# A mixture-of-experts kernel on one core: Pool's third and fourth weight gathers wait for the first group's products

## Chip, cores, metric

One core of a Trainium2 chip runs the whole program. The metric is device time in microseconds of one execution; smaller is better. The engines named below are TensorE (PE, and PEld for its weight loads), VectorE (DVE), ScalarE (ACT), GpSimd (POOL) and SyncE (SP).

## What is computed

Input `x` is 32 x 64 x 256. A cumulative sum of its positive part turns it into a very sparse train of spikes, a router picks two of eight experts for each token, and each expert is a two-layer network 256 to 1024 to 256. The result is added to `x`. Cut to what matters:

```python
c = cond[:, None, :] + cumsum(relu(x) * 0.001, axis=1)
spikes = (floor(c) - shifted floor(c)) / 0.001
probs = softmax(spikes_flat @ router_w.T)
top_v, top_i = top_k(probs, 2)
for k in range(2):
    expert_in = rows of spikes sent to each expert, up to its capacity
    h = gelu(einsum('ech,ehf->ecf', expert_in, w1))
    y = einsum('ecf,efh->ech', h, w2)
    out += y[token's slot] * gate
return x + out
```

A token with no spike adds nothing, and a token with spikes needs only those rows of `w1` that belong to its spiking channels. `w1` is (8, 256, 1024) and `w2` is (8, 1024, 256), both float32.

## The kernel before, in words

The first 23 us find the spikes: `x` is loaded, summed on PE, compared, compacted into 256 token slots, and routed. What follows is a second half that works on the four pairs of experts d = 0 to 3 (experts 2d and 2d+1), which the code also calls groups.

For each pair, DVE makes an index of the rows of `w1` that are wanted (`make_index`, L1086 to L1090, semaphore `indexed`). POOL then issues an indirect DMA that gathers these rows, up to 128 rows of 1024 floats, into `w1_got[:, d, :]` (`gather`, L515 to L521; the profile writes the tile as `w_got`). It first waits for `cleared` (ACT has zeroed that part of the tile) and `indexed`; the landing raises `w1_in[d]`. The four gathers stand one behind the other on POOL, and behind them two gathers of rows of `x` (L529, tile `x_rows`), which are wanted for the last addition, and at the very end two scatters to the output (L537).

PE then does for each pair `hidden(d)` (L707 to L723, matmuls of L719: `w1_got` against a 0/1 matrix `ev_pair` that sums rows into tokens) and `project(d)` (L725 to L741, matmuls of L739: the activated hidden layer against `w2_sb`), and `combine(d)` (L743 to L757), which brings the result back to token slots. PE's order is written out by hand (L759 to L776):

```python
for d in range(D):
    make_map(d)
    keep_warm(WARM[d])
hidden(0); project(0); take_pairs(); hidden(1); hidden(2); project(1)
combine(0); hidden(3); project(2); combine(1); project(3); combine(2); combine(3)
```

`hidden(0)` writes its eight products in three parts; each last one of `FIRST_PARTS = (3, 5, 7)` raises `h_first` by one (L721), and ACT's `first_gelu` (L877 to L885, activations of L882) waits for each of them in turn. So `h_first` reaches 3 when all products of the first pair are done. `hidden(d)` waits for `w1_in[d]`. `project(d)` waits for `w2_in[2 * d]` before its first matmul and for `w2_in[2 * d + 1]` before its second (L737).

SP issues the plain loads, in one queue: `x`, then the eight 1 MB pieces of `w2` (L400, tile `w_sb` in the profile), and then one 2 MB copy of `x` to the output (L403, semaphore `copied`). The last three pieces of `w2` (experts 5, 6 and 7) and the copy stand behind a wait for all four gathers:

```python
for e in range(E):
    if e == E - 3:
        for d in range(D):
            sp.wait_ge(w1_in[d], 16)
    sp.dma_start(w2_sb[:, e, :, :], w2[e]...).then_inc(w2_in[e], 16)
...
sp.dma_start(out_tiles, x_sb[:, :, :]).then_inc(copied, 16)
```

The output ends with POOL's two scatters of L537. They add nothing themselves: DVE has put `x` plus the network's result into `ffn_out` (L1193, `out_set`), and the scatter overwrites the rows of the active tokens. So POOL waits for `copied` (L534) and then for `out_set`.

The functions that the diff touches:

Of the kernel before, what the change touches and what calls it, by code (L numbers as in the profile page):

```python
# [25 lines left out]
def adaln_ffn_kernel(nc, x, cond, router_w, w1, w2, out):  # L26
# [26 lines left out]
    FIRST_PARTS = (3, 5, 7)  # L53
# [12 lines left out]
    with ExitStack() as ctx:  # L66
# [6 lines left out]
        def sem(name):  # L73
            return ctx.enter_context(nc.semaphore(name))
# [243 lines left out]
        h_first = sem("h_first")  # L318
# [105 lines left out]
        def _(pool):  # L424
# [90 lines left out]
            def gather(d):  # L515
                pool.wait_ge(cleared, d + 1)
                pool.wait_ge(indexed, d + 1)
                g.indirect_dma_start(  # L518
                    out=w1_got[:, d, :], out_offset=None, in_=w1_rows[:, :],
                    in_offset=bass.IndirectOffsetOnAxis(ap=w1_index[:, d:d + 1], axis=0),  # L520
                    bounds_check=E * H - 1, oob_is_err=False, compute_op=ALU.bypass).then_inc(w1_in[d], 16)  # L521

            for d in range(D):
                gather(d)
# [783 lines left out]
```

## Time and profile before

| | us |
|---|---|
| median of three timed runs | 62.3 (61.98 to 62.65) |
| the profiled execution's own time | 61.57 |
| its span, first to last instruction | 59.8 |
| PE busy in the span | 51.1 (86%) |
| DVE busy | 34.3 (57%) |
| ACT busy | 27.5 (46%) |
| POOL busy | 21.2 (36%) |

The span is 1.77 us shorter than the time of the same execution; what lies around it is not in the trace. Times in the rows below count from the start of the span. A row of the timeline is a run of like instructions on one engine; a row of the chain is a stretch of the path that ended last.

### The profile page before, as it was taken

To read this page: it belongs to the slowest core of one execution; us is meant where nothing else is said; L and a number is where in the kernel's file an instruction comes from. 1 tells how busy PE (TensorE), PEld (TensorE's weight loads), DVE (VectorE), ACT (ScalarE), POOL (GpSimd) and SP (SyncE) were. 2 spreads that over 40 slices of the span, in tenths; PEclk is the share of its full clock that TensorE was granted. 3 is DMA by queue.
4 is the path that set the end of the run, shared out by engine and by line. 5 is a ranking of instruction groups with operands and counts; after the bars stand their busy time and mean duration, and the time that the engine had idled before them with its cause. 6 is when DMAs were issued, how large, how long until landed. Compare 5 with 4: busy or idle time off the path is not lost.

```text
span 59.8 us, 1187 instructions
## 1 busy us (share of the span) xinstructions
PE 51.1 (86%) x388; PEld 31.0 (52%) x388; DVE 34.3 (57%) x152; ACT 27.5 (46%) x47; POOL 21.2 (36%) x64
## 2 busy tenths in 40 slices
PE   2999999999987899979999999999999999991000
PEld 1324466673532443333976699765986576560000
DVE  3399999966779767999897084940600052035000
ACT  0499899862557891470170027700699720000000
POOL 5799997583021800647776000000000000002730
PEclk9999999999999999999999999999999999999995
DMA  0499999999999999225888329999999998000220
GB/s 0 106 326 304 360 343 356 360 348 346 349 334 347 347 349 351 75 63 162 277 241 324 143 54 295 347 290 377 350 345 375 394 370 317 22 0 0 80 74 11
DMA packets 13545, 14.82 MB, mean 248 GB/s; under 512 B 648, under 2 KB 13040, under 8 KB 13536
## 3 DMA queue, kind: packets, MB, share of 16 engines
q1 hardware_dynamic: 12608, 12.62, 65.2%
q0 software_dynamic: 816, 2.01, 10.4%
q10 hardware_dynamic: 112, 0.07, 0.5%
q8 instruction: 5, 0.08, 0.5%
q14 instruction: 4, 0.03, 0.2%
HBM read 13.08 MB, written 2.36 MB: 258 GB/s over the span
## 4 chain that ended last, share of the span: by engine, by line
PE 68%; DVE 12%; DMA 5%; issue 4%; POOL 3%; ACTq 1%; POOLq 0%; DVEq 0%
PE bank L739 24%; PE bank L719 13%; PE bank L549 8%; DMA router_rows<-in_L_ffn_router_w_dram 5%; POOL out_dram L537 3%; PE bank L570 3%; PE bank L580 3%; PE bank L577 3%; DVE ev_lane L1083 2%; PE bank L755 2%; PE bank L589 2%; PE bank L560 2%; ACTq L826 1%; PE bank L685 1%; PE bank L756 1%
## 5 line engine op out<-in xcount | busy, mean ns | idle before, releaser
L549 PE MATMUL bank<-ones_b 128*128 128x512 bf16 x49 | 14.0, 413 | 1.1 <-POOL ones_b L427 1.1
L739 PE MATMUL bank<-w_sb,spare_sb 128*64 128x256 f32 x128 | 14.7, 382 | 0.0
L739 PEld LDWEIGHTS bank<-w_sb,spare_sb 128*64 128x64 f32 x128 | 8.8, 137 | 4.5
L537 POOL DMA_INDIRECT out_dram<-floors,out_index x2 | 2.0, 1016 | 22.7 <-DVE floors L1193 22.3
L719 PE MATMUL bank<-ev_pair,w_got 128*128 128x128 f32 x64 | 7.8, 278 | 0.0
L719 PEld LDWEIGHTS bank<-ev_pair,w_got 128*128 128x128 f32 x64 | 7.4, 192 | 0.5 <-DMA w_got<-in_L_ffn_w_dram,w_index 0.5
L1100 DVE TENSOR_SCALAR rate<-bank,pair_gate 128x256 f32<-128x256 f32 x4 | 1.9, 484 | 9.5 <-PE bank L739 9.5
L549 PEld LDWEIGHTS bank<-ones_b 128*128 128x128 bf16 x49 | 4.2, 103 | 5.2 <-issue 1.9
L518 POOL DMA_INDIRECT w_got<-in_L_ffn_w_dram,w_index x4 | 4.1, 1019 | 5.2 <-DVE w_index L1089 4.6
L892 ACT ACTIVATE spare_sb<-bank 128x512 f32<-128x512 f32 x6 | 3.5, 592 | 5.1 <-PE bank L719 5.1
L993 DVE SCALAR_TENSOR_TENSOR x_lo<-x_sb,x_hi 128x512 fp32r<-128x512 f32 x7 | 4.6, 692 | 0.1
L841 ACT ACTIVATE x_hi<-x_sb 128x512 fp32r<-128x512 f32 x7 | 4.3, 629 | 0.3
L830 ACT COPY w_got<-zero 128x1024 f32<-128x1024 f32 x4 | 4.1, 1039 | 0.0
L924 ACT ACTIVATE x_over<-x_sb,x_bound 128x4096 bf16<-128x4096 f32 x1 | 3.7, 3706 | 0.0
L577 PE MATMUL bank<-x_hi,cum_r 128*128 128x512 f32 x7 | 3.3, 478 | 0.0
L919 ACT CAST y_hi<-rate 128x256 fp32r<-128x256 f32 x3 | 1.2, 402 | 4.6 <-DVE rate L1100 4.6
L570 PE MATMUL bank<-theta,spread 96*128 96x256 bf16 x16 | 3.1, 278 | 0.0
L1083 DVE TENSOR_SCALAR ev_lane<-slot,event_at 128x128 bf16<-128x128 bf16 x16 | 3.1, 248 | 0.0
L1002 DVE TENSOR_SCALAR floors<-bank 128x512 bf16<-128x512 f32 x4 | 2.7, 686 | 0.6 <-PE bank L570 0.6
L848 ACT ACTIVATE floors<-bank,above 128x512 bf16<-128x512 f32 x4 | 2.7, 681 | 0.5 <-PE bank L570 0.5
L580 PE MATMUL bank<-x_lo,cum_r 128*128 128x512 f32 x7 | 2.9, 408 | 0.0
L882 ACT ACTIVATE spare_sb<-bank 128x256 f32<-128x256 f32 (+1 forms) x3 | 1.3, 453 | 3.3 <-PE bank L719 3.2
(221 smaller groups left out, 80.5 us busy)
## 6 DMA issues: line engine op xcount, KB each, us to landing
w_sb<-in_L_ffn_w_dram SPq DMA_DIRECT2D x8, 1024.0 KB, 10.6
x_sb<-in_x_dram SPq DMA_DIRECT2D x8, 256.0 KB, 4.5
out_dram<-x_sb SPq DMA_DIRECT2D x1, 2048.0 KB, 14.5
cond<-in_cond_dram ACTq DMA_DIRECT2D x2, 32.0 KB, 2.2
w_got<-in_L_ffn_w_dram,w_index POOLq DMA_INDIRECT x4, 5.0
cond<-in_cond_dram SPq DMA_DIRECT2D x1, 32.0 KB, 1.9
x_rows<-in_x_dram,out_index POOLq DMA_INDIRECT x2, 3.5
out_dram<-floors,out_index POOLq DMA_INDIRECT x2, 2.8
```

Source lines behind the costliest of these rows:

```text
L518: g.indirect_dma_start(out=w1_got[:, d, :], out_offset=None, in_=w1_rows[:, :], in_offset=bass.IndirectOffsetOnAxis(ap=w1_index[:, d:d + 1 ...
L537: g.indirect_dma_start(out=out_rows[:, :], out_offset=bass.IndirectOffsetOnAxis(ap=out_index[:, t:t + 1], axis=0), in_=ffn_out[:, t, :], i ...
L549: nc.tensor.matmul(bank[2][:, 0:4 * P], ones_b[:, :], ones_b[:, :].unsqueeze(1).to_broadcast([P, 4, P]), start=True, stop=True)
L570: mm = nc.tensor.matmul(CUM[g % 4][:, i * H:(i + 1) * H], spread[:, BPT * j:BPT * (j + 1), :].rearrange("k b t -> k (b t)"), theta3[:, :], ...
L577: nc.tensor.matmul(CUM[g % 4][:, 0:GW], cum_r[:, :], x_hi[:, g % RING, :, :].rearrange("p j c -> p (j c)"), start=True, stop=False)
L580: nc.tensor.matmul(CUM[g % 4][:, 0:GW], cum_r[:, :], x_lo[:, g % RING, :, :].rearrange("p j c -> p (j c)"), start=False, stop=False)
L719: mm = nc.tensor.matmul(to, w1_got[:, d, f * P:(f + 1) * P], ev_pair[:, d, :], start=True, stop=True)
L739: mm = nc.tensor.matmul(Y[d % 2][at, :], hT[:, d % 2, f, at], w2_sb[:, 2 * d + side, f, :], start=(f == 0), stop=(f == FC - 1))
L830: nc.scalar.copy(w1_got[:, d, :], zero1[:, 0:1].to_broadcast([P, FFN])).then_inc(cleared, 1)
L841: nc.scalar.activation((x_hi[:, g % RING, :, :] if g else x_whole).rearrange("p j c -> p (j c)"), x_sb[:, 2 * g:2 * g + 2, :].rearrange("p ...
L993: v.scalar_tensor_tensor(x_lo[:, g % RING, :, :].rearrange("p j c -> p (j c)"), x_sb[:, 2 * g:2 * g + 2, :].rearrange("p j c -> p (j c)"), ...
L1083: ins = v.tensor_scalar(ev_lane[:, t, e, :], slot1[:, 0:EVENTS], event_at[:, t, e:e + 1], None, ALU.is_equal)
```

## The change

Inside `gather`, one more wait for d = 2. The wait stands on POOL, so that the gather of d = 3 and all that POOL issues later stand behind it too.

```diff
             def gather(d):
                 pool.wait_ge(cleared, d + 1)
                 pool.wait_ge(indexed, d + 1)
+                if d == 2:
+                    pool.wait_ge(h_first, len(FIRST_PARTS))
                 g.indirect_dma_start(
```

No instruction moves to another place on any engine. POOL's program of the changed kernel, from the last work ahead of the gathers to the end (lines below the edit are two higher than before; `w_got` is `w1_got`, and what an instruction waits for stands in brackets):

```order
L512 TENSOR_SCALAR ev_info<-info 128x16 [waits info_set]
L520 DMA w_got<-in_L_ffn_w_dram,w_index 128x1024 [waits indexed,cleared] x2
L520 DMA w_got<-in_L_ffn_w_dram,w_index 128x1024 [waits h_first,indexed,cleared]
L520 DMA w_got<-in_L_ffn_w_dram,w_index 128x1024 [waits indexed,cleared]
L531 DMA x_rows<-in_x_dram,out_index 128x256 [waits index_set,rows_clear,far_in]
L531 DMA x_rows<-in_x_dram,out_index 128x256
L539 DMA out_dram<-floors,out_index 2048x256 [waits out_set,copied]
L539 DMA out_dram<-floors,out_index 2048x256 [waits out_set]
```

Before, the four gathers waited for `indexed` and `cleared` alone; now the third has `h_first` too, and the fourth gather and both gathers of `x_rows` come after it.

SP's program, the same in both kernels, from the loads of `x` to the read of the verdict that comes after the copy (`w_sb` is `w2_sb`):

```order
L395 DMA x_sb<-in_x_dram 128x2x256 x8
L400 DMA w_sb<-in_L_ffn_w_dram 128x8x256 x5
L400 DMA w_sb<-in_L_ffn_w_dram 128x8x256 [waits w1_in2,w1_in3,w1_in1,w1_in0]
L400 DMA w_sb<-in_L_ffn_w_dram 128x8x256 x2
L403 DMA out_dram<-x_sb 128x16x256 [waits x_in4,x_in5,x_in3,x_in6,x_in2,x_in7,x_in1,x_in0]
L406 TENSOR_LOAD verdict [waits verdict_set,copied]
```

Nothing moved here; the sixth piece of `w2` waits for the landing of all four gathers, and two more pieces and the copy are queued behind it.

## Rows read from the trace of the kernel before

**Rows 1.** Chain that ended last, from 27 us on: start us, us, what.

```profile
27.21 1.32 PE bank L549 x6
28.53 0.00 issue
28.53 2.05 PE bank L719 x16
30.59 3.60 PE bank L739 x32
...
34.42 3.77 PE bank L719 x32
...
42.47 1.78 PE bank L719 x16
44.26 3.60 PE bank L739 x32
...
48.53 3.60 PE bank L739 x32
...
53.59 0.44 DVE floors L1193
...
54.93 1.03 POOL out_dram L537
```

**Rows 2.** Waits of PEld, 28.4 to 53.6 us: waited for, us in total, times, longest.

```profile
PEld bank L755 <- issue: 1.2, 3, 0.4
PEld bank L719 <- DMA w_got<-in_L_ffn_w_dram,w_index: 0.5, 1, 0.5
```

**Rows 3.** Timeline, gathers on POOL: start us, us, what [idle before <- releaser].

```profile
24.45 1.10 POOL L518 DMA_INDIRECT w_got<-in_L_ffn_w_dram,w_index  x1 [3.82 <-DVE w_index L1089]
26.37 0.99 POOL L518 DMA_INDIRECT w_got<-in_L_ffn_w_dram,w_index  x1 [0.82 <-DVE w_index L1089]
27.67 0.99 POOL L518 DMA_INDIRECT w_got<-in_L_ffn_w_dram,w_index  x1 [0.31 <-issue]
28.96 0.99 POOL L518 DMA_INDIRECT w_got<-in_L_ffn_w_dram,w_index  x1 [0.30 <-issue]
31.57 1.01 POOL L529 DMA_INDIRECT x_rows<-in_x_dram,out_index  x1 [0.30 <-issue]
```

**Rows 4.** Line L518 in three windows: first gather, second gather, third and fourth together.

```profile
DMA to landing us min/median/max: 4.0/4.0/4.0
DMA to landing us min/median/max: 4.6/4.6/4.6
DMA to landing us min/median/max: 5.3/5.3/5.3
```

**Rows 5.** SP's timeline: start us, us, what.

```profile
34.36 0.37 SPq L400 DMA_DIRECT2D w_sb<-in_L_ffn_w_dram  x1
34.77 0.58 SPq L400 DMA_DIRECT2D w_sb<-in_L_ffn_w_dram  x1
35.39 1.60 SPq L400 DMA_DIRECT2D w_sb<-in_L_ffn_w_dram  x1
37.29 3.23 SPq L403 DMA_DIRECT2D out_dram<-x_sb  x1
```

**Rows 6.** Landing of sixth and eighth w2 piece (L400) and copy (L403), each alone.

```profile
DMA to landing us min/median/max: 6.0/6.0/6.0
DMA to landing us min/median/max: 10.9/10.9/10.9
DMA to landing us min/median/max: 14.5/14.5/14.5
```

**Rows 7.** Timeline: DVE finishes the first two indices; two activations of the first gelu.

```profile
23.39 0.16 DVE L1089 SCALAR_TENSOR_TENSOR w_index<-map_got 128x1 int32<-128x1 f32 x1
25.36 0.16 DVE L1089 SCALAR_TENSOR_TENSOR w_index<-map_got 128x1 int32<-128x1 f32 x1
L882 ACT ACTIVATE spare_sb<-bank x2: 377/380/384, 30.2 to 30.6; 128x256 f32<-128x256 f32 x2
```

**Rows 8.** Line L529, both gathers of x rows.

```profile
DMA to landing us min/median/max: 3.4/3.5/3.6
```

**Rows 9.** Windows: stretch, length, busy PE, PEld, DVE, ACT, POOL, PEclk, DMA share, GB/s.

```profile
35.00:36.00 1.00, 1.00 (x11) 1.00 (x10) 0.96 (x4) 0.45 (x1) 0.00 (x0) 1.00 0.48 89
37.00:46.30 9.30, 9.30 (x83) 7.02 (x83) 3.00 (x12) 5.46 (x7) 0.00 (x0) 1.00 1.06 349
46.30:51.00 4.70, 4.70 (x44) 3.02 (x42) 1.20 (x4) 1.54 (x5) 0.00 (x0) 1.00 1.00 351
54.00:58.00 4.00, 0.04 (x2) 0.00 (x0) 0.57 (x4) 0.00 (x0) 2.03 (x2) 1.00 0.16 52
```

## Prediction, made before the run

> **What bounds the kernel now.** I read the chain that ended last first. From 27 us on it lies on PE without a break: six filler matmuls (L549), then `hidden(0)` at 28.53, `project(0)` at 30.59, and so on to `project(3)` at 48.53; then DVE's last additions, and POOL's scatter at 54.93 [rows 1]. The waits of PEld in that stretch say the same from the other side: there is no wait for a weight or an activation after the first one, 0.5 us for the first gather at 28.5, and 1.2 us of issue between operands that are there [rows 2]. So in the second half nothing but PE's own work sets the end. A change of the gathers can shorten the run only ahead of 28.53, and can lengthen it by making something late that is now early.
>
> Then the gathers. POOL issues them at 24.45, 26.37, 27.67 and 28.96 [rows 3], and they take 4.0, 4.6, 5.3 and 5.3 us to land [rows 4]: at 28.45, 30.97, 32.97 and 34.26. The first lands just as PE's filler ends, so PE loses next to nothing. The others are early: `hidden(2)` follows `hidden(1)` at about 36.3 (my sum: both lie in the 32 records from 34.42 on, 3.77 us, of which `hidden(1)` has the first half), and `hidden(3)` begins at 42.47 [rows 1].
>
> Last, the queue that waits for the gathers. SP issues the sixth piece of `w2` at 34.36, which is 0.1 us after the fourth gather has landed, the seventh at 34.77, the eighth at 35.39, the copy of `x` at 37.29 [rows 5]. The sixth lands after 6.0 us at 40.36, the eighth after 10.9 at 46.3, the copy after 14.5 at 51.8 [rows 6]. From 37 us to 51 us these transfers keep the DMA engines full, share 1.00 to 1.06 at 349 to 351 GB/s [rows 9], so nothing in that block can be made up later: it ends as much later as it starts. That is the place to look at. The slack of each: the sixth piece is wanted by `project(2)` at 44.26 + 0.1 (its second matmul; 3.60 us / 32 is 0.11 each), slack 4.0 us; the eighth by `project(3)` at 48.53 + 0.1, slack 2.35; the copy by POOL before its scatter, where `out_set` comes at 53.59 + 0.44 = 54.03, slack 2.23 [rows 1].
>
> **The change, part by part.** *The wait itself.* `h_first` reaches 3 when `hidden(0)` ends, 28.53 + 2.05 = 30.58; ACT's last activation of that group begins at 30.6, which agrees [rows 1, 7]. After a wait POOL needs time to start an indirect DMA: the first index is done at 23.55 and the gather begins at 24.45, the second at 25.52 and 26.37, so 0.85 to 0.9 us [rows 3, 7]. The third gather therefore begins at 30.6 + 0.9 = 31.5 in place of 27.67, and the fourth 1.3 us behind it (the spacing of 27.67 and 28.96) at 32.8 in place of 28.96. Both move by 3.83 us. Nothing is added to any engine's work.
>
> *The third gather.* It now starts with nothing in flight, as the first gather did, so I give it 4.0 us: 35.5, which is 0.8 us before `hidden(2)`. With 5.3 us it would land at 36.8 and cost 0.5 us there, but that would only use up a part of the stall below, not add to it.
>
> *The fourth gather.* Its landing sets the sum. From below: 4.0 us, that of a gather alone, 36.8. From above: 5.3 us, its own of before, when it was the fourth in a row, 38.1. It is now the second of two, as the second gather was, so I take the nearest row, 4.6 us: 37.4. `hidden(3)` at 42.47 does not feel any of the three. SP's block is put off by 37.4 - 34.26 = 3.15 us (2.55 to 3.85).
>
> *What stands behind them on POOL.* The two gathers of `x_rows` also move by 3.83, the second from 31.57 to 35.4 [rows 3]; with 3.4 to 3.6 us to land [rows 8] it is there at 38.9, wanted only at 53.59. But before it landed 0.6 us after SP's block began, and now it lands 1.4 us after. The block starts slowly in any case (89 GB/s in its first microsecond [rows 9]), and these gathers are small; I add 0.1 us, between 0 and 0.3.
>
> *SP's block.* All four transfers start and end 3.15 + 0.1 = 3.25 us later. The sixth piece: 43.6, still 0.75 before 44.36. The eighth: 49.55, so PE stalls in `project(3)` for 3.25 - 2.35 = 0.9 us, and `out_set` comes at 54.93. The copy: 51.8 + 3.25 = 55.05, 1.02 us behind the 54.03 of now. POOL's scatter waits for the later of the two, which are almost equal: so the price is not their sum but about 1.0 us. Both come from the same put-off minus a slack that differs by 0.1 us. POOL's 0.9 us from release to scatter and the two scatters are as before.
>
> *What could be won.* The first gather lands at 28.45, and the third begins to be issued at 27.67 and needs almost 1 us of POOL before there is anything to move [rows 3, 4], so it can hardly slow the first. Even if the first came earlier, PE has its six fillers until 28.53 [rows 1]: at most 0.1 us. The second gather may land earlier than 30.97, but is not wanted before 34.4.
>
> *Sum.* +1.0 us on the profiled execution: its span 59.8 becomes 60.8, its time 61.57 becomes 62.6. That execution is 0.7 us below the median of the timed runs, 62.3; I put the same microsecond on the median: 63.3, 1.6% more. With the put-off of 2.55 it would be +0.3, with 3.85 and the 0.3 of the `x_rows` +1.9.
>
> *A rule against this sum.* The gathers took 4.0 to 5.3 us [rows 4]. The Trainium skill ("DMA: Bandwidth & Descriptors", section on the anatomy of one DMA on the gpsimd path) has a gather's time as about 2.0 us plus its bytes at 436 GB/s, by which 128 rows of 4 KB would need an estimated 3.2 us. By that the fourth gather would land at 36.0, the block would be put off by 1.75 us, less than either slack, and the kernel would take as long as before. The trace does not agree with it: no gather here landed in under 4.0 us.
>
> **Rivals.** *No change, because the gathers land sooner.* The mechanism: with a pause of three microseconds behind the second gather, the third and fourth are moved by idle DMA engines and take 4.0 us each, or less. Then the block is put off by 2.55 us or less, 0.3 over the slack of the copy at most: 62.3 to 62.6. For it: the latency grows from 4.0 to 5.3 along the row of four, as if each waited for those ahead [rows 4]. Against: the fourth is still issued only 1.3 us behind the third, closer than the second behind the first (1.92), and that one took 4.6. The point from which it decides is a put-off of 2.23 us; under it the change costs nothing, and this is the case on the other side of mine. The quicker gathers of the rule just cited would end here too.
>
> *Slower by more.* The fourth gather keeps 5.3 us because its price is a matter of issue and completion and not of those ahead, and the `x_rows` gathers disturb the start of the block: put-off 3.85 to 4.15, +1.6 to +1.9, 63.9 to 64.2. For it: the third and the fourth took the same 5.3.
>
> *Faster.* Gathers one and two run without the third's traffic and `hidden(0)` starts earlier. Capped at 0.1 us above, 62.2; to be faster by more the matmuls themselves would have to run quicker beside fewer transfers, and the trace has PE without a gap with the DMA share at 0.48 as at 1.06 [rows 9].
>
> *The clock.* A PE that stands still for 0.9 us might be granted 1.2 in place of 2.4 GHz afterwards, and `project(3)` at that clock would cost some 3.5 us more. Against: after PE's last work the granted clock is still 1.00, which is 2.4 GHz, through 54 to 58 us, with PE all but idle [rows 9].
>
> That the change does nothing can be left out: POOL is ready for the third gather at 27.4, three microseconds before the signal.
>
> **How the numbers follow.** About 1% (0.6 us) is what a measurement of this kernel can tell from no change. My forecast (put-off 2.9 to 3.6, +0.7 to +1.4): 0.50. Slower by more, the clock included: 0.16. Gathers sooner: 0.30. Faster by anything that shows: 0.04. The put-off that is just 1% is 2.85 us, a fourth gather of 4.3 us; a little of the third case (0.02) reaches over it. So slower 0.68, same 0.28, faster 0.04. The range goes from no change with a little luck, 62.1, to the dearest put-off, 64.2; my own case alone is 63.0 to 63.7.
>
> **What would show it.** Right: in the profile of the changed kernel the third gather begins near 31.5 and the fourth near 32.8; SP's sixth piece is issued near 37.5; PE waits about 0.9 us for `w_sb` in `project(3)`, and nowhere else; the last scatter begins near 55.9, released by the copy or by DVE. Wrong: a fourth gather that lands before 36.5; PE waiting in `hidden(2)`; `project(3)` running with no wait for `w_sb`; the copy landing before 54 us; or `hidden(0)` beginning visibly before 28.5.

## Result and the profile after

The changed kernel takes 64.64 us (median of 10 runs, 63.89 to 67.12) where the kernel before takes 62.32 (median of 10): the ratio is 1.039, 95% interval 1.032 to 1.045, so it is slower by 2.4 us. The ratio leaves out, on both sides, the executions that are more than 1.5% above the fastest of their kernel. Forecast were 63.3 us, 1.0 us more; the direction was right, the size less than half of what came.

The profiled execution took 64.12 us with a span of 62.3. Its end, as the chain that ended last has it (start us, us, what):

```profile
29.19 2.06 PE bank L721 x16
...
32.12 0.46 POOL w_got L520
...
33.42 5.57 DMA w_got<-in_L_ffn_w_dram,w_index
...
39.07 0.37 SPq L400
...
41.83 14.78 DMA out_dram<-x_sb
...
57.44 1.02 POOL out_dram L539
```

Before, the chain ran along PE from 28.5 us to the end [rows 1]. Now it leaves PE when `hidden(0)` has ended, goes to POOL (the held third gather), through the landing of the fourth gather to SP, and through the copy of `x` to POOL's scatter. These are the queues behind the wait.

POOL's gathers in the timeline (start us, us, what, [idle before <- releaser]):

```profile
24.97 1.10 POOL L520 DMA_INDIRECT w_got<-in_L_ffn_w_dram,w_index  x1 [3.81 <-DVE w_index L1091]
26.88 0.99 POOL L520 DMA_INDIRECT w_got<-in_L_ffn_w_dram,w_index  x1 [0.82 <-DVE w_index L1091]
32.12 0.99 POOL L520 DMA_INDIRECT w_got<-in_L_ffn_w_dram,w_index  x1 [4.24 <-PE bank L721]
33.42 0.99 POOL L520 DMA_INDIRECT w_got<-in_L_ffn_w_dram,w_index  x1 [0.30 <-issue]
```

and their time to landing, the third alone and the fourth alone (line L520 in two windows):

```profile
DMA to landing us min/median/max: 4.2/4.2/4.2
DMA to landing us min/median/max: 5.6/5.6/5.6
```

Against [rows 3, 4]: the first two are issued as before (1.91 us apart, 1.92 there), the third begins 0.9 us after `hidden(0)` ends (29.19 + 2.06 = 31.25), the fourth 1.3 behind it. The third lands after 4.2 us, the fourth after 5.6, where it took 5.3 as the last of four.

This execution began `hidden(0)` at 29.19 and not at 28.53: its first gather was already issued 0.5 us later, where the chain of this execution goes through a landing of `x`, and took 4.2 us and not 4.0. So times are best compared from the start of `hidden(0)`. SP's block of three pieces of `w2` and the copy (its first issue) came 34.36 - 28.53 = 5.83 us after it before, and 39.07 - 29.19 = 9.88 now: a put-off of 4.05 us. The last scatter began 56.26 - 28.53 = 27.73 us after it before, and 58.78 - 29.19 = 29.59 now: 1.86 us more. The difference of the two, 2.2, is the slack.

What PE does at that slack (timeline of the changed kernel: `project(2)`, `project(3)`, and DVE's last additions):

```profile
44.83 3.93 PE L741 MATMUL bank<-w_sb,spare_sb 128*64 128x256 f32 x32
49.36 0.65 PE L741 MATMUL bank<-w_sb,spare_sb 128*64 128x256 f32 x2
50.98 3.67 PE L741 MATMUL bank<-w_sb,spare_sb 128*64 128x256 f32 x30 [0.97 <-DMA w_sb<-in_L_ffn_w_dram]
56.09 0.79 DVE L1195 TENSOR_TENSOR floors<-bank,x_rows 128x256 f32<-128x256 f32 x2 [0.92 <-PE bank L751]
```

`project(3)` does its first matmul (two records), then stands until the eighth piece of `w2` has landed. From its start to its end it takes 50.98 + 3.67 - 49.36 = 5.29 us, where such a group takes 3.67 without a wait: 1.62 us longer. (The 0.97 in brackets is less, because the ends of matmuls are modelled; the weight loads waited 1.4 us.) `project(2)` takes 3.93 us, so the sixth piece is late too, by 0.26. Together that is 1.88 us, the 1.86 of above. `hidden(2)` has no wait. `out_set` comes at 56.09 + 0.44 = 56.53 and the copy lands at 41.83 + 14.78 = 56.61: two separate paths, level within 0.1 us.

### The profile page after: what moved, and what is told of

It reads as the page before. It is cut to its first block, busy times and chain, and to the rows that moved or that the text cites. A ratio compares the mean times of both kernels' runs of the same rounds, so it can differ in the third digit from the quotient of the medians.

```text
span 62.3 us, 1187 instructions
## 1 busy us (share of the span) xinstructions
PE 52.5 (84%) x388; PEld 31.9 (51%) x388; DVE 34.4 (55%) x152; ACT 27.5 (44%) x47; POOL 21.0 (34%) x64
## 4 chain that ended last, share of the span: by engine, by line
DMA 47%; PE 19%; DVE 9%; issue 8%; SPq 6%; POOL 4%; ACT 1%; POOLq 0%; DVEq 0%; ACTq 0%
DMA out_dram<-x_sb 24%; DMA w_got<-in_L_ffn_w_dram,w_index 16%; DMA x_sb<-in_x_dram 7%; SPq L400 4%; PE bank L721 3%; POOL out_dram L539 3%; PE bank L551 3%; PE bank L582 3%; PE bank L572 2%; PE bank L591 2%; PE bank L579 2%; SPq L395 1%; DVE x_lo L995 1%; DVE floors L1004 1%; ACT x_hi L843 1%
## 5 line engine op out<-in xcount | busy, mean ns | idle before, releaser
L741 PE MATMUL bank<-w_sb,spare_sb 128*64 128x256 f32 x128 | 15.6, 383 | 1.0 <-DMA w_sb<-in_L_ffn_w_dram 1.0
L741 PEld LDWEIGHTS bank<-w_sb,spare_sb 128*64 128x64 f32 x128 | 9.7, 137 | 5.6 <-DMA w_sb<-in_L_ffn_w_dram 1.4
L1102 DVE TENSOR_SCALAR rate<-bank,pair_gate 128x256 f32<-128x256 f32 x4 | 1.9, 483 | 11.4 <-PE bank L741 11.4
L520 POOL DMA_INDIRECT w_got<-in_L_ffn_w_dram,w_index x4 | 4.1, 1019 | 9.2 <-DVE w_index L1091 4.6
```

Source lines behind the costliest of these rows:

```text
L520: g.indirect_dma_start(out=w1_got[:, d, :], out_offset=None, in_=w1_rows[:, :], in_offset=bass.IndirectOffsetOnAxis(ap=w1_index[:, d:d + 1 ...
L741: mm = nc.tensor.matmul(Y[d % 2][at, :], hT[:, d % 2, f, at], w2_sb[:, 2 * d + side, f, :], start=(f == 0), stop=(f == FC - 1))
```

## Experiments

Theory A: the price is the put-off of SP's block beyond a slack of about 2.2 us, and the put-off is set by the landing of the fourth gather. Rivals: the hold costs by itself on POOL or PE (B); only one of the two paths out of the block pays, the copy (A1) or the stall of PE (A3), where A as it stands (A2 in the expectations) has both level; the gathers of rows of `x` slow the fourth gather (C), or the third gather ahead of it does (D). All are edits of the changed kernel.

| run | edit | block after `hidden(0)` starts | put-off | last scatter, more than before | ratio to before (95%) |
|---|---|---|---|---|---|
| changed kernel | | 9.88 | 4.05 | 1.86 | 1.039 (1.032 to 1.045) |
| e1 | block after two gathers | 2.55 | -3.28 | 6.86 | none (67.86 us) |
| e2 | hold the fourth only | 7.46 | 1.63 | 0.0 | 1.002 (0.998 to 1.006) |
| e3 | hold to the first signal | 8.62 | 2.79 | 0.71 | 1.015 (1.008 to 1.022) |
| e4 | rows of x first | 10.10 | 4.27 | 2.42 | 1.044 (1.038 to 1.051) |
| e5 | half a copy | 10.09 | 4.26 | 2.02 | 1.045 (1.038 to 1.052) |
| e6 | other w2 pieces | 9.98 | 4.15 | 2.14 | 1.033 (1.025 to 1.041) |
| e7 | both | 9.94 | 4.11 | 0.49 | 0.998 (0.994 to 1.001) |
| e8 | block after three gathers | 8.54 | 2.71 | 1.60 | 1.020 (1.016 to 1.025) |
| e9 | before again | 5.64 | -0.19 | 0.0 | 0.998 (0.993 to 1.003) |
| e10 | changed kernel again | 9.77 | 3.94 | 1.83 | 1.044 (1.037 to 1.052) |
| e11 | rows of x between | 11.10 | 5.27 | 3.42 | 1.053 (1.043 to 1.063) |
| e12 | e8 again | 8.74 | 2.91 | 1.65 | none (one run, 65.61 us) |

The third to fifth columns come from each run's trace, as worked out above (start of SP's first issue of the block, and of the last scatter, less the start of `hidden(0)`; then less 5.83 and 27.73). In e1, e8 and e12 PE also waited for a gather, so there the last column is not the price of the put-off alone.

**e1: the block no longer waits for the held gathers.**

```diff
-                    for d in range(D):
+                    for d in range(2):
                         sp.wait_ge(w1_in[d], 16)
```

> The hold stays, but SP's block (last three pieces of w2 and the copy of x) waits for the first two gathers only. Theory A (the cost is that this block starts 4.05 us later against hidden(0), less a slack of 2.2): the block starts about 2.5 us after hidden(0) begins, no stall in project(3), the copy lands well before out_set, and the time is back within 1% of before, 62.0 to 62.9; the two held gathers now share the DMA engines with w2, so a stall of up to 0.7 us in hidden(2) is possible. Theory B (the late gathers and rows of x cost by themselves, on POOL or PE): 64.6 as in the changed kernel.

Measured: median 67.86 us (65.66 to 68.97), where 62.0 to 62.9 was expected; even the shortest is 1 us above the changed kernel's median. The traced execution is the longest. The block did start early, 2.55 us after `hidden(0)`, and no `w2` piece was waited for. But the held gathers now ran beside it (PE's timeline, then both held gathers on line L520):

```profile
34.45 2.05 PE L721 MATMUL bank<-ev_pair,w_got 128*128 128x128 f32 x16
40.23 3.78 PE L721 MATMUL bank<-ev_pair,w_got 128*128 128x128 f32 x16 [3.73 <-DMA w_got<-in_L_ffn_w_dram,w_index]
```

```profile
DMA to landing us min/median/max: 8.6/8.8/9.1
```

A gather beside the `w2` stream takes 8.6 us in place of 4.2, and `hidden(2)` waits 3.73 us for it, where the expectation allowed 0.7. The experiment does not separate A from B, as it exchanged one late transfer for another; it shows what SP's wait is there for.

**e2: hold the fourth gather only.**

```diff
-                if d == 2:
+                if d == 3:
```

> Only the fourth gather is held, the third goes at once. Theory A: the fourth begins 3.0 us after hidden(0) does, lands 4.0 to 4.6 us later, so the block is put off by 1.4 to 2.0 us, under the slack of 2.2: no change, within 1% of before (62.0 to 62.9). If a held gather that is the first of its kind in flight takes 5.6 us as the fourth did in the changed kernel, the put-off is 2.9 and the time 63.0. Theory B (the hold itself costs): 64 or more.

Measured: no change, ratio 1.002. The fourth gather, now issued 3.95 us behind the third, took 4.4 us, and SP's block began at 36.27 (timeline of SP, then line L520 in the fourth's window):

```profile
36.27 3.17 SPq L400 DMA_DIRECT2D w_sb<-in_L_ffn_w_dram  x3
```

```profile
DMA to landing us min/median/max: 4.4/4.4/4.4
```

That is a put-off of 1.63 us, below the slack, and it cost nothing: B falls, for a gather was held on POOL with all that stands behind it.

**e3: hold only to the first signal.**

```diff
-                    pool.wait_ge(h_first, len(FIRST_PARTS))
+                    pool.wait_ge(h_first, 1)
```

> The hold ends at the first of the three signals of h_first, which PE raises 0.9 us before the third (29.7 against 30.6). Theory A, slope one between put-off and time: 0.9 us less than the changed kernel, 63.7. Theory B (a hold of any length costs the same, for instance by the extra wait): 64.6.

Measured: 63.1 us by the ratio, in the trace 0.71 us over before with a put-off of 2.79: between nothing and the changed kernel, as A has it, with the stall of `project(3)` down to 4.39 - 3.67 = 0.7 us:

```profile
48.72 4.39 PE L741 MATMUL bank<-w_sb,spare_sb 128*64 128x256 f32 x32
```

The median of all its runs, 64.0, is nearer to the changed kernel than the ratio is; the trace decides for A, the times alone would not.

**e4: the rows of x ahead of the hold.** POOL issues gathers one and two, both gathers of L529, and then the held two.

```diff
-            for d in range(D):
+            for d in range(2):
                 gather(d)
             ...
+            for d in range(2, D):
+                gather(d)
```

> The two gathers of x rows are issued ahead of the hold and no longer behind the fourth gather. If they are what makes the fourth gather take 5.6 us in place of the 4.6 of the forecast (theory C: rows issued behind a gather take engines from it), it lands after 4.6 and the time is 1.0 us below the changed kernel, 63.6. If the fourth is slow because of the third ahead of it (theory D), it still takes 5.3 to 5.6 us and the time is 64.4 to 64.6.

Measured: ratio 1.044, no better. The held gathers took 4.3 and 5.8 us (line L520, both):

```profile
DMA to landing us min/median/max: 4.3/5.1/5.8
```

C falls: with nothing behind it the fourth is as slow as in the changed kernel. Nor are the DMA engines full while it is slow: in the last 2.8 us before it landed (36.2 to 39.0) they were 22% busy on average, at 79 GB/s.

**e5, e6, e7: one path, the other, both.** e5 copies half of `x` and leaves the other half of the output out. e6 lets `project(3)` read the `w2` pieces of experts 4 and 5, so the result leaves experts 6 and 7 out; their pieces are still loaded, and SP waits for them behind the copy. e7 does both.

```diff
-            sp.dma_start(out_tiles, x_sb[:, :, :]).then_inc(copied, 16)
+            sp.dma_start(out_tiles[:, 0:TILES // 2, :], x_sb[:, 0:TILES // 2, :]).then_inc(copied, 16)
```

```diff
-                            pe.wait_ge(w2_in[2 * d + side], 16)
+                            pe.wait_ge(w2_in[(2 * d if d < 3 else 4) + side], 16)
...
-  ... w2_sb[:, 2 * d + side, f, :],
+  ... w2_sb[:, (2 * d if d < 3 else 4) + side, f, :],
```

> The changed kernel, but the copy of x to the output moves only its first half (1 MB); the other half of the output is left out. The copy then lands some 2.7 us earlier, ahead of out_set. Theory A2 (two paths of the block end level, eighth piece of w2 through project(3) and the copy): the stall in project(3) stays and sets the end, 0 to 0.3 us less than the changed kernel, 64.3 to 64.6. Theory A1 (the copy alone is the price): about 2.3 us less, 62.3.

> The changed kernel, but project(3) reads the pieces of experts 4 and 5 in place of 6 and 7 (the result of those two experts is replaced), so that it has nothing late to wait for; all pieces are still loaded, and the copy is whole. Theory A2: the stall in project(3) goes, the copy still lands at the same time and sets the end, 64.3 to 64.6. Theory A3 (the stall of PE alone is the price): about 62.5 to 62.9, with a stall of up to 0.3 us in project(2) left.

> Both edits together: half a copy, and project(3) reads the pieces of experts 4 and 5. Theory A2: nothing late is left but the sixth piece in project(2) (up to 0.4 us), so the time is within 1% of before, 62.2 to 62.9, although the gathers are held and the block starts as late as in the changed kernel. If something else pays for the hold, 63.5 or more.

Measured: 1.045, 1.033 and 0.998 of before. Taking away one path gains nothing that can be told, taking away both gains all. The chains say why. e5, whose copy lands at 42.71 + 11.4 = 54.1, ahead of `out_set`, ends through the eighth piece and `project(3)`:

```profile
40.41 10.80 DMA w_sb<-in_L_ffn_w_dram
51.21 0.04 issue
51.25 3.67 PE bank L741 x30
...
56.37 0.44 DVE floors L1195
...
57.70 1.03 POOL out_dram L539
```

e6, without that stall, ends through the copy:

```profile
42.71 14.31 DMA out_dram<-x_sb
...
57.86 1.02 POOL out_dram L541
```

e7 ends on PE again, though its gathers are held and its block starts 4.1 us late (chain, from `project(2)` on):

```profile
45.06 4.10 PE bank L743 x32
...
49.84 3.60 PE bank L743 x32
...
54.90 0.43 DVE floors L1197
...
56.23 1.03 POOL out_dram L541
```

The one thing left is 4.10 - 3.60 = 0.5 us in `project(2)` for the sixth piece, which is the 0.49 of the table; the timed runs do not show it. A1 and A3 fall, and B again: the hold with its delay of every gather costs nothing once nothing waits for the block.

**e8: the block waits for three gathers.**

```diff
-                    for d in range(D):
+                    for d in range(3):
                         sp.wait_ge(w1_in[d], 16)
```

> The hold stays whole; SP's block waits for the first three gathers and no longer for the fourth. Theory A: the block starts after the third gather has landed, 7.2 us after hidden(0) begins (5.8 before, 9.9 in the changed kernel), a put-off of 1.4 us, under the slack; the fourth gather shares the DMA engines with w2 and may take 7 to 9 us as in the first experiment, landing at 40 to 42, before hidden(3) wants it. So no change, 62.2 to 62.9. If the hold costs by itself, 64 or more.

Measured: 1.020, where no change was expected. The third gather took 5.5 us here and `hidden(2)` waited for it (PE's timeline, then that gather's landing):

```profile
37.28 2.05 PE L721 MATMUL bank<-ev_pair,w_got 128*128 128x128 f32 x16 [0.62 <-DMA w_got<-in_L_ffn_w_dram,w_index]
```

```profile
DMA to landing us min/median/max: 5.5/5.5/5.5
```

The block began at 37.32, 8.54 after `hidden(0)`, and its eighth piece then landed 11.93 us after its issue (10.9 before [rows 6]), with the fourth gather still in flight when the block began. The price adds up from two waits: `hidden(3)` began 0.88 us later after `hidden(0)` than before, and `project(3)` took 4.42 - 3.67 = 0.75 us longer, 1.63 together for the 1.60 of the table. That the third gather took 5.5 and not 4.2 was not foreseen. The fourth took 5.5 as well and landed 9.7 us after `hidden(0)` began, as in the changed kernel (9.7 and 9.8 in its two traces): the pair was done no later, but its first gather landed later.

**e9, e10, e12: the kernels once more.**

> The kernel before, unchanged, for a second trace of it. The first trace of before began hidden(0) at 28.5 us, that of the changed kernel at 29.2, and the eight edits at 28.6 to 29.3. If that difference is chance, ahead of anything the change touches, this trace may begin hidden(0) anywhere in 28.5 to 29.3, and from there to the last scatter's start it takes 27.7 us as the first did. If the change delays hidden(0), it begins at 28.5 again. Time 62.3.

> The changed kernel, unchanged, for a second trace and more times. Theory A: from hidden(0) to the last scatter's start 27.7 us plus the put-off of SP's block less 2.1 (29.6 in its first trace); the fourth gather lands 2.2 to 2.8 us after the third. Time 64.4 to 64.7.

> The kernel whose SP block waits for three gathers, once more, for a second trace. In its first the third gather took 5.5 us in place of the 4.2 to 4.4 of five other runs, and hidden(2) waited 0.6 us for it. If that was chance, it takes 4.2 to 4.5 here, the block starts 7.2 us after hidden(0), and the time is 62.5 to 63; if it comes from the edit, 5.5 again and 63.8.

Before began `hidden(0)` at 28.89 in its second trace and started the last scatter at 56.61, 27.72 us later; the changed kernel began `hidden(0)` at 28.92 and the last scatter at 58.48, 29.56 later. So the later `hidden(0)` of the first trace was chance, and the 1.8 to 1.9 us behind it is not. The fourth gather took 5.5 us again. The kernel of e8 repeated its third gather of 5.7 us and `hidden(2)`'s wait (0.83 us), so this belongs to the edit; what in it slows that gather was not found. That this one execution took 65.61 us, where 63.8 was expected, comes from ahead of everything that the edits touch: `hidden(0)` began at 30.52 (28.78 in e8), and between 20 and 24 us PE's granted clock was 0.64 on average, part of the time at 1.2 GHz, with PE busy for 3.3 of the 4 us before; in e8 it was 1.00 there.

**e11: the rows of x between the third and the fourth gather.**

```diff
-            for d in range(D):
+            for d in range(3):
                 gather(d)
             ...
+            gather(3)
```

> The changed kernel with both gathers of x rows issued between the third and the fourth gather, so that the fourth is issued 3.9 us behind the third in place of 1.3. Theory D (a gather waits for the one ahead of it, and one with none in flight takes 4.0 to 4.4 us): the fourth takes about 4.4 us from its issue, lands 11.3 us after hidden(0) begins, the block is put off by 5.5 and the time is 66.0. If the 5.6 us of the changed kernel are this gather's own (its rows), it lands 12.5 after, and the time is 67.

Measured: 65.7 us, ratio 1.053. The fourth gather, issued 3.9 us behind the third, took 4.2 us (chain):

```profile
35.83 4.18 DMA w_got<-in_L_ffn_w_dram,w_index
```

D stands in this form: the same gather, with the same rows, takes 4.2 to 4.4 us when it is issued 3.9 us or more behind the one ahead (e2, e11), and 5.2 to 5.8 when it is issued 1.3 us behind one (changed kernel, e3 to e8, e10, e12). The third had not landed when the fourth was issued, by 1.05 us in e2 and 0.5 in e11. But the DMA engines carry nothing yet when a gather has just been issued (changed kernel, 32.12 to 33.50 us, behind the issue of the third: 0 GB/s), and in e2 they stood still from 32.74 to 33.24 us, between the two. Issued 1.3 us apart, two gathers are on the engines together. The gathers issued 1.3 us behind another in the two traces of before took 5.3 to 5.4, and the third of e2 5.0; those 1.9 us behind one took 4.6 to 5.4.

What makes a gather so close behind another slow stays open. It is not a fixed distance between landings: that is 2.2 to 2.8 us for the held pair in most runs (in the changed kernel 33.42 + 5.57 = 38.99 against 32.12 + 4.2 = 36.3), but 1.3 in e8 and e12, and 1.3 between the third and the fourth of before [rows 3, 4]. Nor do gathers land in the order of their issue: the first gather of rows of `x` in the changed kernel, issued at 34.71 with 3.6 us to land, is there at 38.3, ahead of the fourth. And e8 and e12 have a third gather that was slow with no gather in flight ahead of it, only the fourth close behind.

The Trainium skill ("DMA: Bandwidth & Descriptors", section on queues, rings and completion order) says that each DMA engine takes turns between the queues that have work for it, a packet at a time. The 8.6 us of a gather beside the `w2` stream in e1, in place of 4.2, agree with that, though no run here separates it from other causes.

## Why the prediction went wrong

- *What bounds the kernel, and where the price would arise:* shown. PE without a gap before, SP's block behind the four gathers, no wait in `hidden(2)`, a stall in `project(3)`, the copy level with it. The stall was forecast as 0.9 us and measured 1.62. e2 and e7 show that the hold costs nothing by itself.
- *Start of the held gathers:* forecast 0.9 us after the signal and 1.3 apart; measured 0.87 and 1.30.
- *The third gather:* 4.0 us taken, 4.2 measured.
- *The fourth gather is the term that failed.* It was given 4.6 us, the row of the second gather, "the nearest row"; it took 5.57 and 5.5 in the two traces, above even the 5.3 that was kept as the upper bound. The second gather had been issued 1.92 us behind its neighbour and not 1.30, a difference that the rival "no change" named and the sum did not use; nor is that row steady, as the second gather took 5.4 in the other trace of before (e9). The rows with the spacing of 1.30 were those of the third and the fourth themselves, 5.3 us each [rows 3, 4]. With them the fourth would have come at 38.1, and the put-off at 3.84, or 3.94 with the sum's 0.1 for the rows of `x`; forecast were 3.25, measured are 4.05 and 3.94.
- *From the put-off to the end:* forecast was a slack of 2.23 us for the copy and 2.35 for the eighth piece, and a slope of one behind it. The traces give 4.05 less 1.86, 2.2; e3, 2.1; e10, 2.1; e11, 1.85; and nothing for e2's 1.63. The 0.75 us that were to be left for the sixth piece were not, since the put-off was 0.8 longer: `project(2)` waited 0.26.
- *The rows of x:* 0.1 us was added for them. e4 shows no gain when they are out of the way; the term can't be told from nothing.
- *The sum:* +1.0 forecast, +1.86 and +1.83 in the two traces, counted from `hidden(0)`. The put-off accounts for 0.8 of this difference. The timed runs say more, 2.4 us by the ratio, and that half microsecond stays open. A later `hidden(0)` in the changed kernel is not the steady reason: e2 and e7 have the same program ahead of it and cost nothing. Nor are its longest runs, for the shortest, 63.89 against 61.59, lie 2.3 us apart too. Its runs also spread further (63.89 to 67.12 against 61.59 to 62.71); what the longer ones lose was not traced.
- *The rivals:* "slower by more" comes nearest in size, its put-off of 3.85 to 4.15 holding the 4.05, though the measured 64.64 is above its 64.2. But its reason fell: it had the fourth gather keep 5.3 us whatever was ahead, and the rows of `x` disturb the block, and e2, e11 and e4 show neither. That its put-off came is luck as far as its mechanism goes. "The gathers land sooner" had the right mechanism for the third gather (4.2 us in place of 5.3) and named what spoke against it for the fourth, the spacing of 1.3 us; that is what came. The rule of the Trainium skill ("DMA: Bandwidth & Descriptors", anatomy of one DMA on the gpsimd path), about 2.0 us plus the bytes at 436 GB/s, does not agree with the traces: no gather of rows of `w1` in any of them landed in under 4.0 us. The clock: in the changed kernel the granted clock stayed at 1.00, 2.4 GHz, through the stall of `project(3)`.

## What to carry to other kernels

A wait on an issuing engine is paid by whatever waits for the landings behind it: follow the semaphores to the next queue and compare its put-off with the slack of every path that leaves it, since two level paths must both be freed before anything is gained. When gathers follow each other closely, take the time of the second from a row with the same spacing, and not from the nearest place in the order. A wait that keeps a bulk load behind a latency-bound gather may be what makes the gather fast; take it away only with the gather's own deadline in sight (e1: 8.6 and 9.1 us without it).

## What was not expected of the hardware

The two held gathers of up to 128 rows, sharing the DMA engines with SP's block of 1 MB pieces, took 8.6 and 9.1 us in place of 4.2 and 5.6 (e1). PE's wait of 3.73 us there had a second price: its granted clock fell to 0.50, which is 1.2 GHz, and the next group, 1.95 us otherwise, took 3.78. This need not come in every execution: over the whole of the traced one, 68.97 us, the mean granted clock was 0.920, over the shortest of that kernel, 65.66 us, it was 0.992. After the stall of the changed kernel (1.62 us by the group's length) the clock had not fallen. The windows of e1 (length, busy PE, PEld, DVE, ACT, POOL, PEclk, DMA share, GB/s):

```profile
36.00:40.00 4.00, 0.50 (x5) 0.31 (x3) 2.91 (x13) 1.13 (x3) 0.47 (x1) 0.93 1.00 362
40.20:44.00 3.80, 3.77 (x18) 3.54 (x18) 0.00 (x0) 0.60 (x1) 0.00 (x0) 0.50 1.08 345
48.00:50.00 2.00, 2.00 (x19) 1.54 (x16) 0.72 (x2) 0.67 (x2) 0.00 (x0) 1.00 1.02 361
```

And of the changed kernel, around its stall:

```profile
49.40:51.00 1.60, 0.62 (x5) 0.17 (x4) 0.71 (x3) 0.37 (x1) 0.00 (x0) 1.00 1.09 367
```
